# One transformer decoder on one core: value products of two units done together

## The chip, the cores and the metric

The kernel runs on one core of a Trainium2 chip. The time is that of the device, in microseconds (us), from the first instruction of the program to its last. The engines are named as in the profile: PE is TensorE (matmul; PEld its weight loads), DVE is VectorE, ACT is ScalarE, POOL is GpSimd, SP is SyncE, which starts the DMAs here. Each engine works through its own queue of instructions in order; they wait for one another by semaphores.

## The reference

Four attention blocks run one after the other over x (8 sequences of 256 tokens, 128 features) and a context (8 x 64 x 64): one with 16 heads and a gate, one with a single head, a decoder of six layers, and a last single-head block. Nearly all of the time goes to the six layers, and the change is in their self-attention. With `_ln` a layer norm and 16 heads of 64:

```python
def step(t, p):
    tn = _ln(t, norm_g, norm_b)
    t = _mha(tn, tn, skv, sq, sow, sob, tgt_mask) + t      # self-attention, 256 x 256 scores per head
    tn = _ln(t, norm_g, norm_b)
    t = _mha(src, tn, ckv, cq, cow, cob, src_mask) + t     # cross attention, 256 x 64 scores per head
    tn = _ln(t, pg, pb)
    t = t + (jax.nn.relu(tn @ w1 + b1) @ w2 + b2)
    return (t, None)

def _mha(s, t, kv_w, q_w, o_w, o_b, mask):
    k, v = jnp.split(s @ kv_w, 2, axis=-1)
    k, v, q = (_heads(k), _heads(v), _heads(t @ q_w))
    scores = jnp.einsum('bhqd,bhkd->bhqk', q, k) * D ** (-0.5)
    scores = jnp.where(mask[:, None] == 0, jnp.float32(-1000000000.0), scores)
    o = jnp.einsum('bhqk,bhkd->bhqd', jax.nn.softmax(scores, axis=-1), v)
    return o.transpose(0, 2, 1, 3).reshape(t.shape[0], t.shape[1], H * D) @ o_w + o_b
```

## The kernel before

The 2048 tokens are cut into four groups of 512 (two sequences each). A **unit** is one pair of heads of one sequence: two heads with 256 x 256 scores. A group has 8 head pairs and 2 sequences, so 16 units; a layer has 64, and units 2p and 2p+1 are the two sequences of one head pair. `schedule()` writes one list of steps, and every engine's program walks through that list and emits its own instructions of each step, so the list sets the order in every queue. Its main loop has one **iteration** k per unit, 384 in all, and some at the end to empty the pipeline. Sixteen iterations, one group in one layer, are called a **block** here, and s is the iteration within the block, from 0 to 15.

The steps of a unit are spread over iterations:

- `qk`: queries and keys of one head pair for both sequences, six 128x512 matmuls into two psum tiles (L588 to L590), for two units at once. ACT rounds them to a high part (L1104), DVE subtracts to get the low part (L1416). Their buffers are double. Before the change it stands in even iterations, for the pair of the next two.
- `sc`: the scores (L826), twelve matmuls into two psum tiles. DVE adds the mask and takes the negative maximum (L1437, four times), ACT the exponential with its sum (L1118, four times).
- `nm`, one iteration later: DVE's reciprocal (L1443), POOL's rescaling of the unit's tile (L1613, two halves).
- `tu`, two later: eight transposes (L838) into two psum tiles; ACT copies the first (L1124), DVE the second (L1447) to `pt`, which has two buffers.
- `va`, three later: value products (L856), one psum tile; ACT copies it to `oT` (L1128), which has two halves in turn.
- `op`, four later: two 128x128 matmuls (L870) that add the unit's part of the output projection to a psum tile held for the whole group.

The rest of a layer runs beside this as a **background chain** for the group whose self-attention is done. The chain is a generator; `tick()`, called twice in each iteration, takes one step from every open chain. It begins at s = 3. In a regular block it does the layer norm (statistics, Newton steps, L1354; transposes L740; ACT's output), the folded keys (L668, L669), the values of the cross attention (L692, L693, at s = 6; copied by DVE in L1271), and then four cross tiles. For a cross tile the scores (`cs`, L588 to L590 and L710) stand in the first tick of an odd iteration, ACT's exponential (`ce`, L1049) in the second, DVE's sums and POOL's rescaling (`cn`, L1576) in the first tick of the even iteration, the transposes (`ct`, L721) in the first tick of the next odd one, and the output products (`co`, L731) in its second. The four tiles' transposes are so at s = 9, 11, 13 and 15. Behind them come a layer norm, the feed-forward part (L895, L904, at s = 3 and 4 of the next block) and the next layer's norm. In the first block of each later layer there are also the products of cross-attention weights (L886), from s = 9 to 13.

All psum tiles come from one ring of eight banks (`Banks.take`): each take gets the next bank and waits for whoever empties what was in it. One bank is held for the output of the group, so mostly seven go round, and which tile waits for which depends on the number of takes between them. `Waits` leaves out a wait that the engine has already done.

Of the kernel before, what the change touches and what calls it, by code (L numbers as in the profile page):

```python
# [168 lines left out]
def schedule():  # L169
# [186 lines left out]
    qk(0)  # L356
    for n in range(GT):
        v(0, 0, n)
    for k in range(total + 4):
        slot, s = k // 16, k % 16  # L360
        l, g, u = where(k)
        if k < total:
            add("sc", l, u)
        if 1 <= k <= total:
            add("nm", *where(k - 1)[::2])
# [5 lines left out]
        if k >= 4:  # L371
            add("op", *where(k - 4)[::2])
        if 3 <= k < total + 3:
            add("va", *where(k - 3)[::2])
        if s == 3 and slot:
            back.start(cross(*where(k - 16)[:2], 4 if slot < NLAYER * NG else 2))
        if k < total:
            if k % 2 == 0 and k + 2 < total:
                qk(k // 2 + 1)
            if 3 <= s < 7:  # L380
                v(slot, 1, s - 3)
            if 11 <= s < 15 and slot + 1 < NLAYER * NG:
                v(slot + 1, 0, s - 11)
            if g == NG - 1 and l + 1 < NLAYER:
                if s == 0:
                    add("ld_self", l + 1)
                if s in (2, 9):
                    add("wv", l + 1, s // 9)
                if s in (7, 13):
                    add("sw", l + 1, s // 13)  # L390
                if s == 12:
                    add("ld_wo", l + 1, 0)
            if g == 0:
                if s == 4 and l:
                    add("ld_wo", l, 1)
                if s == (12 if l == 0 else 3):
                    add("ld_cross", l)
                if s == (13 if l == 0 else 9):
                    back.start(cross_weights(l))
                if s == 10 and l == 0:  # L400
                    back.start(cross(-1, 3, 4))
# [16 lines left out]
def decoder_kernel(nc, A, out):  # L418
# [3 lines left out]
    with ExitStack() as ctx:  # L422
# [10 lines left out]
        oT = sb("oT", [128, 2, SEQ])  # L433
# [149 lines left out]
        def tensor(pe):  # L583
# [258 lines left out]
            def va(l, u):  # L842
                g, hp, b = unit(u)
                T = T_of(l, u)
                ps, before = banks.take("va", l, u, free=("act_o", l, u))
                on.wait_ge(*at(*before))
                on.wait_ge(*at("act_tu", l, u))
                on.wait_ge(*at("act_v", l, g, hp // 4, 2 * b))
                for kt in range(2):
                    if kt:  # L850
                        on.wait_ge(*at("dve_v", l, g, hp // 4, 2 * b + 1))
                    for h in range(2):
                        if h:
                            on.wait_ge(*at("dve_tu", l, u))
                        e = slice(64 * (2 * hp + h), 64 * (2 * hp + h) + 64)
                        m = pe.matmul(ps[64 * h:64 * h + 64, 0:SEQ], V[:, 2 * b + kt, e],  # L856
                                      T[:, 512 * h + 256 * kt:512 * h + 256 * kt + 256], start=kt == 0, stop=kt == 1)
                m.then_inc(up("pe_va", l, u), 1)

            def op(l, u):  # L860
                g, hp, b = unit(u)
                if u % 16 == 0:
# [4 lines left out]
                ps, o = banks.at("out", l, g), oT[:, u % 2, :]  # L867
                for a in range(2):
                    c = 256 * b + 128 * a
                    m = pe.matmul(ps[:, c:c + 128], o[:, 128 * a:128 * a + 128], wo[:, hp, :], start=u % 16 == 0 and a == 0,  # L870
                                  stop=u % 16 == 15 and a == 1)
                m.then_inc(up("pe_op", l, u), 1)
                if u % 16 == 15:
                    banks.release("out", l, g)
# [91 lines left out]
        def scalar(act):  # L966
# [159 lines left out]
            def va(l, u):  # L1126
                on.wait_ge(*at("pe_va", l, u))
                act.copy(oT[:, u % 2, :], banks.at("va", l, u)[:, 0:SEQ]).then_inc(up("act_o", l, u), 1)  # L1128
# [34 lines left out]
        def vector(dve):  # L1163
# [285 lines left out]
            def op(l, u):  # L1449
                g = u // 16  # L1450
                if u % 16 == 15:
# [169 lines left out]
        def sync(sp):  # L1621
# [42 lines left out]
            def ld_wo(l, half):  # L1664
                on.wait_ge(*at("pe_op", l - 1, 48 + 8 * half + 7))
# [143 lines left out]
```

## Time and profile before

| | us |
|---|---|
| median of three runs (lowest to highest) | 3198.16 (3195.01 to 3205.92) |
| the profiled execution | 3202.99 |
| its span, first to last instruction | 3201.2 |
| PE busy | 2868.9 (90%) |
| DVE busy | 2287.3 (71%) |
| ACT busy | 1954.0 (61%) |
| POOL busy | 1237.4 (39%) |
| mean granted clock of PE | 0.949 |

The span is that of the profiled execution; it took 4.8 us more than the median of the runs. Busy is the time in which an engine has an instruction at work. A row of the timeline gives start, duration, engine, line, operation, the tiles written and read, and how many records it merges; in brackets stands idle time before it and what ended that. A float32 matmul shows as two records. The rows overlap, so the time of a group of matmuls is best taken from its start to the start of the next. The granted clock is the share of full speed that PE had; 1.0 is 2.4 GHz and 0.5 is 1.2 GHz.

### The profile page before, as it was taken

The page shows a single profiled execution, that of the slowest core. Times are in us where ns is not written, and L with a number is a line of the kernel's source. Part 1 is how long each engine was busy: PE and PEld are TensorE (multiplying, and loading weights), DVE is VectorE, ACT ScalarE, POOL GpSimd, SP SyncE. Part 2 cuts the span into 40 slices and gives each one's busy share as a digit, 9 for nine tenths or more (in the row PEclk, how much of TensorE's full clock was granted, in tenths as well). Part 3 has the DMA queues.
Part 4 walks back from the last instruction along what each step waited for, and adds up shares of the span by engine and source line. Part 5 has one row for each costly group of instructions (what it writes and reads, how often), then busy time and mean ns, then how long its engine had stood idle before and what let it go on. Part 6 is the DMA issues. An engine that isn't in the chain of part 4 may idle for free.

```text
span 3201.2 us, 56833 instructions
## 1 busy us (share of the span) xinstructions
PE 2868.9 (90%) x20986; PEld 2202.2 (69%) x20986; DVE 2287.3 (71%) x6947; ACT 1954.0 (61%) x5401; POOL 1237.4 (39%) x1083
## 2 busy tenths in 40 slices
PE   5688999899899899999899999999999999999985
PEld 3567767677677677677677777777777777677764
DVE  4677777767767777777777777777777777777665
ACT  3265566666666666666666666666666666666652
POOL 4333444443433443343443343343343353343331
PEclk7899899999999999999999999999999999999998
DMA  2000000000000000000000000000000000000000
GB/s 86 14 1 21 1 28 1 1 28 2 29 1 1 1 28 2 29 1 1 1 27 2 29 1 1 1 27 2 29 2 1 1 24 5 15 1 4 1 5 7
DMA packets 18868, 37.17 MB, mean 12 GB/s; under 512 B 2016, under 2 KB 9056, under 8 KB 18464
## 3 DMA queue, kind: packets, MB, share of 16 engines
q1 hardware_dynamic: 18592, 33.53, 3.2%
q8 instruction: 168, 2.75, 0.4%
q14 instruction: 108, 0.88, 0.1%
HBM read 32.47 MB, written 1.05 MB: 10 GB/s over the span
## 4 chain that ended last, share of the span: by engine, by line
PE 57%; DVE 23%; POOL 11%; ACT 6%; issue 1%; DVEq 0%; POOLq 0%
PE ps L856 7%; DVE work L1437 7%; PE ps L838 7%; PE ps L731 6%; PE ps L826 6%; POOL cwork L1576 5%; POOL work L1613 5%; PE ps L588 5%; PE ps L721 4%; PE ps L590 4%; PE ps L589 4%; PE ps L870 3%; PE ps L895 3%; PE ps L904 3%; ACT work L1118 2%; DVE lnbuf L1354 2%
## 5 line engine op out<-in xcount | busy, mean ns | idle before, releaser
L1613 POOL TENSOR_TENSOR work<-work,rden 128x512 f32<-128x512 f32 x768 | 784.1, 1042 | 1362.9 <-DVE rden L1443 1362.9
L1118 ACT ACTIVATE work<-work,nmx 128x256 f32<-128x256 f32 x1536 | 762.2, 497 | 542.8 <-DVE nmx L1437 541.5
L1437 DVE CUSTOM_DVE_ANT_0 work<-ps,maskb,rowscale 128x256 f32<-128x256 f32 x1536 | 650.0, 479 | 156.7 <-PE ps L826 155.6
L856 PE MATMUL ps<-pt,V 128*64 128x256 f32 x3072 | 421.6, 396 | 15.3 <-DVE C_lo L1252 14.4
L838 PE MATMUL ps<-ident,work 128*128 128x128 f32 x3072 | 426.4, 283 | 1.2 <-DVE Vp L1271 0.3
L838 PEld LDWEIGHTS ps<-ident,work 128*128 128x128 f32 x3072 | 354.9, 144 | 48.0 <-issue 15.8
L1416 DVE TENSOR_TENSOR qk_lo<-ps,qk_hi 128x512 fp32r<-128x512 f32 x384 | 258.3, 688 | 128.9 <-ACT qk_hi L1104 128.1
L1118 ACT ACTIVATION_READ_ACCUMULATOR work<-work,nmx 128x1 f32 x1536 | 287.1, 187 | 0.0
L1447 DVE COPY pt<-ps 128x512 f32<-128x512 f32 x384 | 257.4, 670 | 22.3 <-PE ps L838 18.0
L856 PEld LDWEIGHTS ps<-pt,V 128*64 128x64 f32 x3072 | 188.2, 137 | 121.4 <-DVE C_lo L1252 18.0
L826 PE MATMUL ps<-qk_hi 64*128 64x256 f32 x1536 | 262.8, 338 | 8.8 <-DVE lnbuf L1501 4.3
L1104 ACT CAST qk_hi<-ps 128x512 fp32r<-128x512 f32 x384 | 220.3, 593 | 38.3 <-PE ps L590 18.7
L870 PE MATMUL ps<-wo,oT 128*128 128x128 f32 x1536 | 241.5, 281 | 0.0
L1124 ACT COPY pt<-ps 128x512 f32<-128x512 f32 x384 | 220.8, 575 | 26.8 <-PE ps L838 26.1
L731 PEld LDWEIGHTS ps<-Vp,cpt 128*128 128x128 f32 x1792 | 216.8, 195 | 28.7 <-issue 20.1
L826 PEld LDWEIGHTS ps<-qk_hi 64*128 64x128 f32 x1536 | 148.9, 190 | 122.8 <-issue 83.5
L731 PE MATMUL ps<-Vp,cpt 128*128 128x128 f32 x1792 | 227.6, 281 | 4.5 <-DVE t L1410 3.5
L1576 POOL TENSOR_TENSOR cwork<-cwork,crec 128x1024 f32<-128x1024 f32 x106 | 201.8, 1904 | 69.3 <-DVE crec L1294 69.3
L826 PE MATMUL ps<-qk_lo,qk_hi 64*128 64x256 f32 x1536 | 221.7, 284 | 0.0
L826 PE MATMUL ps<-qk_hi,qk_lo 64*128 64x256 f32 x1536 | 221.0, 283 | 0.0
L1128 ACT COPY oT<-ps 128x256 f32<-128x256 f32 x384 | 142.4, 371 | 117.2 <-PE ps L856 116.6
L870 PEld LDWEIGHTS ps<-wo,oT 128*128 128x128 f32 x1536 | 209.9, 198 | 0.6 <-issue 0.5
(220 smaller groups left out, 5601.9 us busy)
## 6 DMA issues: line engine op xcount, KB each, us to landing
wo<-in_wo SPq DMA_DIRECT2D x12, 256.0 KB, 2.6
stage<-in_cqT SPq DMA_DIRECT2D x6, 512.0 KB, 3.6
stage<-in_co SPq DMA_DIRECT2D x6, 512.0 KB, 5.4
w<-in_w SPq DMA_DIRECT2D x12, 256.0 KB, 2.8
stage<-in_wq SPq DMA_DIRECT2D x5, 512.0 KB, 5.0
stage<-in_wk SPq DMA_DIRECT2D x5, 512.0 KB, 5.9
stage<-in_wv SPq DMA_DIRECT2D x5, 512.0 KB, 6.9
wo<-in_mask SPq DMA_DIRECT2D x8, 256.0 KB, 2.7
```

The source lines that it names most:

```text
L731: m = pe.matmul(ps[:, 0:DM], cpt[:, 128 * hp:128 * hp + 128], Vp[:, i // 2, hp, :], start=hp == 0, stop=hp == NHP - 1)
L826: m = pe.matmul(pair[h][:, 256 * a:256 * a + 256], ql[p, hp % 2, 0, q], kl[p, hp % 2, 1, k], start=i == 0, stop=i == 2)
L838: m = pe.transpose(ps[:, 256 * kt + 128 * a:256 * kt + 128 * a + 128], P4[:, a, h, 128 * kt:128 * kt + 128], ident[:, :])
L856: m = pe.matmul(ps[64 * h:64 * h + 64, 0:SEQ], V[:, 2 * b + kt, e], T[:, 512 * h + 256 * kt:512 * h + 256 * kt + 256], start=kt == 0, stop ...
L870: m = pe.matmul(ps[:, c:c + 128], o[:, 128 * a:128 * a + 128], wo[:, hp, :], start=u % 16 == 0 and a == 0, stop=u % 16 == 15 and a == 1)
L1118: e = act.activation(P4[:, a, h, :], P4[:, a, h, :], ACT.Exp, bias=nmx[:, x, c:c + 1], scale=-1.0, accum_out=den[:, x, c:c + 1])
L1124: act.copy(T_of(l, u)[:, 0:512], banks.at("tu", l, u, 0)[:, :]).then_inc(up("act_tu", l, u), 1)
L1416: dve.tensor_tensor(qk_lo[:, hp % 2, i, :], ps[:, :], f(qk_hi[:, hp % 2, i, :]), ALU.subtract).then_inc(up("dve_qk", l, g, hp, i), 1)
L1437: k = dve.tensor_tensor_reduce(P4[:, a, h, :], ps[:, 256 * a:256 * a + 256], maskb[:, n, :], rowscale[:, n:n + 1], BIG, ALU.add, ALU.min, ...
L1447: dve.tensor_copy(T_of(l, u)[:, 512:1024], banks.at("tu", l, u, 1)[:, :]).then_inc(up("dve_tu", l, u), 1)
L1576: pool.tensor_tensor(P3, P3, crec[:, x, :].unsqueeze(2).to_broadcast([128, NH, NCTX]), ALU.mult).then_inc(up("pool_cn", l, g, i), 1)
L1613: pool.tensor_tensor(P4[:, a, :, :], P4[:, a, :, :], r, ALU.mult).then_inc(up("pool_nm", l, u, a), 1)
```

## The change

Value products and output step now run once for two units, the two sequences of one head pair. `va` takes one psum tile for both and fills its two halves; ACT copies all of it, 128x512, with one instruction; `oT` is one buffer of 512 columns; `op` has four matmuls in place of two calls of two. In the list, `va` stands in every even iteration right behind that iteration's scores, ahead of the reciprocal and the first tick, for the units four and three iterations back. `op` stands in every odd iteration, for the units five and four back. `qk` moves from even to odd iterations and reaches one iteration further ahead (`qk(1)` is added ahead of the loop). The waits of DVE and SP for the last `op` of a group go by the new numbering.

```diff
     total = NLAYER * NG * 16
     qk(0)
+    qk(1)
@@
         if k < total:
             add("sc", l, u)
+        if k >= 4 and k % 2 == 0:
+            add("va", *where(k - 4)[::2])
         if 1 <= k <= total:
             add("nm", *where(k - 1)[::2])
@@
             add("tu", *where(k - 2)[::2])
-        if k >= 4:
-            add("op", *where(k - 4)[::2])
-        if 3 <= k < total + 3:
-            add("va", *where(k - 3)[::2])
+        if k >= 5 and k % 2:
+            add("op", *where(k - 5)[::2])
@@
-            if k % 2 == 0 and k + 2 < total:
-                qk(k // 2 + 1)
+            if k % 2 and k + 3 < total:
+                qk((k + 3) // 2)
@@
-        oT = sb("oT", [128, 2, SEQ])
+        oT = sb("oT", [128, 2 * SEQ])
@@
             def va(l, u):
-                g, hp, b = unit(u)
-                T = T_of(l, u)
+                g, hp, _ = unit(u)
                 ps, before = banks.take("va", l, u, free=("act_o", l, u))
                 on.wait_ge(*at(*before))
+                for b in range(2):
+                    T = T_of(l, u + b)
+                    on.wait_ge(*at("act_tu", l, u + b))
+                    on.wait_ge(*at("act_v", l, g, hp // 4, 2 * b))
+                    for kt in range(2):
+                        if kt:
+                            on.wait_ge(*at("dve_v", l, g, hp // 4, 2 * b + 1))
+                        for h in range(2):
+                            if h:
+                                on.wait_ge(*at("dve_tu", l, u + b))
+                            e = slice(64 * (2 * hp + h), 64 * (2 * hp + h) + 64)
+                            m = pe.matmul(ps[64 * h:64 * h + 64, SEQ * b:SEQ * b + SEQ], V[:, 2 * b + kt, e],
+                                          T[:, 512 * h + 256 * kt:512 * h + 256 * kt + 256], start=kt == 0, stop=kt == 1)
                 m.then_inc(up("pe_va", l, u), 1)
@@
-                for a in range(2):
-                    c = 256 * b + 128 * a
-                    m = pe.matmul(ps[:, c:c + 128], o[:, 128 * a:128 * a + 128], wo[:, hp, :], start=u % 16 == 0 and a == 0,
-                                  stop=u % 16 == 15 and a == 1)
+                ps = banks.at("out", l, g)
+                for a in range(GT):
+                    c = slice(128 * a, 128 * a + 128)
+                    m = pe.matmul(ps[:, c], oT[:, c], wo[:, hp, :], start=hp == 0 and a == 0, stop=hp == NHP - 1 and a == GT - 1)
                 m.then_inc(up("pe_op", l, u), 1)
@@
-                act.copy(oT[:, u % 2, :], banks.at("va", l, u)[:, 0:SEQ]).then_inc(up("act_o", l, u), 1)
+                act.copy(oT[:, :], banks.at("va", l, u)[:, :]).then_inc(up("act_o", l, u), 1)
```

Where this moves instructions is shown at three places. Lines below the one that was added count one or two more in the changed kernel. The first is PE's queue in the odd iteration 9 of a block, from the unit's transposes to the next scores, before:

```order
L838 MATMUL ps<-ident,work 128x128 x8
L870 MATMUL ps<-wo,oT 128x128 x2
L856 MATMUL ps<-pt,V 64x256 x4
L731 MATMUL ps<-Vp,cpt 128x128 x8
L826 MATMUL ps<-qk_hi 128x256 x2
```

and now:

```order
L839 MATMUL ps<-ident,work 128x128 x8
L872 MATMUL ps<-wo,oT 128x128 x4
L589 MATMUL ps<-tn_hi,wqk_hi 128x512
L590 MATMUL ps<-tn_lo,wqk_hi 128x512
L591 MATMUL ps<-tn_hi,wqk_lo 128x512
L589 MATMUL ps<-tn_hi,wqk_hi 128x512
L590 MATMUL ps<-tn_lo,wqk_hi 128x512
L591 MATMUL ps<-tn_hi,wqk_lo 128x512
L732 MATMUL ps<-Vp,cpt 128x128 x8
L827 MATMUL ps<-qk_hi 128x256 x2
```

The value products have left the iteration, the output step is twice as long, and the projection stands between it and the cross output products L731. The second is PE's queue in the even iteration 10 that follows, from its last score matmuls to the next scores, before:

```order
L826 MATMUL ps<-qk_hi,qk_lo 128x256 x2
L838 MATMUL ps<-ident,work 128x128 x8
L870 MATMUL ps<-wo,oT 128x128 x2
L856 MATMUL ps<-pt,V 64x256 x4
L588 MATMUL ps<-tn_hi,wqk_hi 128x512
L589 MATMUL ps<-tn_lo,wqk_hi 128x512
L590 MATMUL ps<-tn_hi,wqk_lo 128x512
L588 MATMUL ps<-tn_hi,wqk_hi 128x512
L589 MATMUL ps<-tn_lo,wqk_hi 128x512
L590 MATMUL ps<-tn_hi,wqk_lo 128x512
L826 MATMUL ps<-qk_hi 128x256 x2
```

and now:

```order
L827 MATMUL ps<-qk_hi,qk_lo 128x256 x2
L858 MATMUL ps<-pt,V 64x256 x8
L839 MATMUL ps<-ident,work 128x128 x8
L827 MATMUL ps<-qk_hi 128x256 x2
L827 MATMUL ps<-qk_lo,qk_hi 128x256 x2
```

Output step and projection have left it, and the value products of two units stand ahead of the transposes. The third is DVE's queue from the first cross tile at s = 7 to the scores of iteration 8 (`ISA` is the mask and maximum), before:

```order
L1280 TENSOR_REDUCE cmx<-ps 128x8
L1285 TENSOR_TENSOR cwork<-ps,cmx 128x512
L1280 TENSOR_REDUCE cmx<-ps 128x8
L1285 TENSOR_TENSOR cwork<-ps,cmx 128x512
L1447 COPY pt<-ps 128x512
L1437 ISA work,nmx<-ps,maskb,rowscale 128x256
```

and now:

```order
L1281 TENSOR_REDUCE cmx<-ps 128x8
L1286 TENSOR_TENSOR cwork<-ps,cmx 128x512
L1281 TENSOR_REDUCE cmx<-ps 128x8
L1286 TENSOR_TENSOR cwork<-ps,cmx 128x512
L1448 COPY pt<-ps 128x512
L1417 TENSOR_TENSOR qk_lo<-ps,qk_hi 128x512 x2
L1438 ISA work,nmx<-ps,maskb,rowscale 128x256
```

The low parts of the projection, which stood behind the scores of iteration 8, now stand ahead of them.

## Rows read from the trace of the kernel before

**Rows 1.** Page, busy per engine; one block: us, PE, PEld, DVE, ACT, POOL, clock.
```profile
PE 2868.9 (90%) x20986; PEld 2202.2 (69%) x20986; DVE 2287.3 (71%) x6947; ACT 1954.0 (61%) x5401; POOL 1237.4 (39%) x1083
...
1292.60:1411.37 118.77, 109.75 (x806) 83.62 (x805) 86.63 (x269) 76.11 (x215) 46.49 (x41) 0.97 0.06 20
```

**Rows 2.** What PE waited for in that block: us in total, times, longest.
```profile
PE ps L588 <- DVE Vp L1271: 3.7, 1, 3.7
PE ps L740 <- DVE lnbuf L1354: 2.5, 1, 2.5
PE ps L721 <- POOL cwork L1576: 2.1, 4, 0.9
```

**Rows 3.** Timeline of PE, iterations 9 and 10 of that block: start, us, records.
```profile
1362.54 1.09 PE L721 MATMUL ps<-ident,cwork 128*128 128x128 f32 x8 [0.88 <-POOL cwork L1576]
1363.39 0.48 PE L588 MATMUL ps<-C_hi,tn_hi 128*128 128x512 f32 x1
...
1365.33 1.04 PE L838 MATMUL ps<-ident,work 128*128 128x128 f32 x8
1366.20 0.61 PE L870 MATMUL ps<-wo,oT 128*128 128x128 f32 x4
1366.74 1.08 PE L856 MATMUL ps<-pt,V 128*64 128x256 f32 x8
1367.76 2.05 PE L731 MATMUL ps<-Vp,cpt 128*128 128x128 f32 x16
1369.74 0.39 PE L826 MATMUL ps<-qk_hi 64*128 64x256 f32 x2
...
1370.65 1.09 PE L838 MATMUL ps<-ident,work 128*128 128x128 f32 x8
...
1373.13 0.50 PE L588 MATMUL ps<-tn_hi,wqk_hi 128*128 128x512 f32 x1
...
1374.71 0.38 PE L826 MATMUL ps<-qk_hi 64*128 64x256 f32 x2
...
1376.57 1.09 PE L721 MATMUL ps<-ident,cwork 128*128 128x128 f32 x8 [0.88 <-POOL cwork L1576]
```

**Rows 4.** Timeline of DVE and POOL in iteration 10.
```profile
1370.74 0.48 DVE L1437 CUSTOM_DVE_ANT_0 work<-ps,maskb,rowscale 128x256 f32<-128x256 f32 x1 [0.60 <-PE ps L826]
...
1372.36 0.17 DVE L1443 RECIPROCAL rden<-den 128x4 f32<-128x4 f32 x1
...
1374.75 1.38 DVE L1416 TENSOR_TENSOR qk_lo<-ps,qk_hi 128x512 fp32r<-128x512 f32 x2 [0.28 <-ACT qk_hi L1104]
...
1372.62 2.04 POOL L1613 TENSOR_TENSOR work<-work,rden 128x512 f32<-128x512 f32 x2 [6.70 <-DVE rden L1443]
1374.61 1.90 POOL L1576 TENSOR_TENSOR cwork<-cwork,crec 128x1024 f32<-128x1024 f32 x1
```

**Rows 5.** Page, costliest groups: busy us, mean ns, idle before.
```profile
L870 PE MATMUL ps<-wo,oT 128*128 128x128 f32 x1536 | 241.5, 281 | 0.0
L1124 ACT COPY pt<-ps 128x512 f32<-128x512 f32 x384 | 220.8, 575 | 26.8 <-PE ps L838 26.1
...
L1128 ACT COPY oT<-ps 128x256 f32<-128x256 f32 x384 | 142.4, 371 | 117.2 <-PE ps L856 116.6
```

**Rows 6.** Iteration 6: timelines of DVE and PE; clock behind PE's two longest waits.
```profile
1341.85 0.17 DVE L1443 RECIPROCAL rden<-den 128x4 f32<-128x4 f32 x1
...
1345.27 1.40 DVE L1271 COPY Vp<-ps 64x512 f32<-64x512 f32 x2
...
1346.72 0.79 PE L588 MATMUL ps<-wv_hi,tn_hi 128*128 128x512 f32 x1 [3.67 <-DVE Vp L1271]
...
1304.40:1309.30 4.90, 4.90 (x25) 3.46 (x25) 3.50 (x14) 3.21 (x10) 3.17 (x3) 0.65 0.06 15
1346.72:1350.00 3.28, 3.28 (x7) 2.15 (x7) 3.17 (x6) 0.00 (x0) 0.00 (x0) 0.50 0.36 86
```

**Rows 7.** PE's waits at the cross transposes in a block with cross-weight products, 1168.2 to 1292.6.
```profile
PE ps L721 <- POOL cwork L1576: 1.1, 2, 0.9
```

More of the change, by code:

```diff
@@ L842, in va @@
             def va(l, u):
-                g, hp, b = unit(u)
-                T = T_of(l, u)
+                g, hp, _ = unit(u)
                 ps, before = banks.take("va", l, u, free=("act_o", l, u))
                 on.wait_ge(*at(*before))
[L847 to L857, printed above, removed]
+                for b in range(2):
[11 more added lines that the diff above has]
+                                          T[:, 512 * h + 256 * kt:512 * h + 256 * kt + 256], start=kt == 0, stop=kt == 1)
                 m.then_inc(up("pe_va", l, u), 1)
             def op(l, u):
-                g, hp, b = unit(u)
-                if u % 16 == 0:
+                g, hp, _ = unit(u)
+                if hp == 0:
                     ps, before = banks.take("out", l, g, free=("dve_out", l, g), hold=True)
@@ L866, in op @@
                 on.wait_ge(*at("act_o", l, u))
-                ps, o = banks.at("out", l, g), oT[:, u % 2, :]
-                for a in range(2):
-                    c = 256 * b + 128 * a
-                    m = pe.matmul(ps[:, c:c + 128], o[:, 128 * a:128 * a + 128], wo[:, hp, :], start=u % 16 == 0 and a == 0,
-                                  stop=u % 16 == 15 and a == 1)
+                ps = banks.at("out", l, g)
+                for a in range(GT):
+                    c = slice(128 * a, 128 * a + 128)
+                    m = pe.matmul(ps[:, c], oT[:, c], wo[:, hp, :], start=hp == 0 and a == 0, stop=hp == NHP - 1 and a == GT - 1)
                 m.then_inc(up("pe_op", l, u), 1)
-                if u % 16 == 15:
+                if hp == NHP - 1:
                     banks.release("out", l, g)
@@ L1450, in op @@
                 g = u // 16
-                if u % 16 == 15:
+                if u % 16 == 14:
                     tv = t[:, GT * g:GT * g + GT, :]
@@ L1664, in ld_wo @@
             def ld_wo(l, half):
-                on.wait_ge(*at("pe_op", l - 1, 48 + 8 * half + 7))
+                on.wait_ge(*at("pe_op", l - 1, 48 + 8 * half + 6))
                 load_wo(l, half)
```

## The prediction

> **What bounds the kernel now.** I read the busy shares of the page first, then one regular block of 16 iterations (1292.60 to 1411.37 us of the trace, 118.77 us long): the busy time per engine, what TensorE waited for, and then TensorE's queue row by row. TensorE is busy for 90% of the span and for 109.75 of 118.77 us of the block; no other engine comes near [rows 1]. So the block is TensorE's own work plus 9.0 us of waits: above all 3.7 us in iteration 6, 2.5 us in iteration 2 and four waits of together 2.1 us at the cross transposes L721 [rows 2]. The last four are small but decisive here: they mean that in iterations 9, 11, 13 and 15 TensorE is just ahead of a chain through the other engines. In this stretch it is the chain that sets the pace, and any TensorE work saved on its far side only lengthens the wait.
>
> The chain [rows 3, 4]: the scores of iteration 10 start at 1369.74. VectorE can begin on them at 1370.74 (L1437), reaches the reciprocal L1443 at 1372.36, GpSimd rescales the unit from 1372.62 for 2.04 us (L1613), then the cross tile from 1374.61 for 1.90 us (L1576), and the transposes L721 follow at 1376.57. From the start of the even iteration's scores to the transposes: 6.83 us, whatever TensorE does in between. TensorE itself needs 4.97 us for the even iteration (1369.74 to 1374.71) and 0.95 us for the next scores, so it waits 0.88 us. The period of a cross tile is therefore the odd iteration from its transposes to the next scores (1362.54 to 1369.74, 7.20 us) plus the fixed 6.83 us.
>
> **Part 1: TensorE's work as such.** The matmuls are the same ones. The 128x128 output matmuls and the value products are only grouped by two; per pair of iterations one group of each kind goes away, and with it the switches around it. The output step took 0.54 us for 4 records (1366.20 to 1366.74) where the transposes, 8 records of the same shape, took 0.87 (1365.33 to 1366.20) [rows 3], so two merged cost about 0.87 instead of 1.08, 0.2 us less. The value products took 1.02 us; merged I allow 1.87 instead of 2.04. Some 0.3 us a pair, 192 pairs: at most 60 us, and only where TensorE is the last to be ready.
>
> **Part 2: ScalarE's copy.** 384 copies of 371 ns become 192 of the size that L1124 does in 575 ns [rows 5]: 142 us become 110. ScalarE loses 32 us of work that hides behind TensorE, so nothing on the path. The output step waits for a longer copy, but it now stands one iteration later, behind scores and transposes (over 1.8 us, [rows 3]); if that cover were gone, 192 x 0.2 = 39 us. The Trainium skill (Perfetto Trace Analysis, Optimizing Scalar/DVE Operations) says that grouping pays where such an engine is saturated, and that splitting may help where it is not saturated but makes others wait. By that rule merging would cost those 39 us; the row shows ScalarE at 61% and no idle time before the output matmuls L870 [rows 1, 5], so I leave it at 0.
>
> **Part 3: where things now stand.** The value products leave the odd iteration for the even one, and the query/key projection (two psums, L588 to L590) leaves the even one for the odd one. In the odd iteration of a cross tile, between the transposes and the next scores, TensorE loses 1.02 (value) and 0.54 (output), and gains 0.87 (output of two) and 1.58 (projection, 1373.13 to 1374.71): +0.89 us by the rows. Part of the 1.58 is the switch to the scores, which the cross output already pays; without it about +0.65. I take +0.75. In the even iteration TensorE now has scores 0.91, values 1.87 and transposes 1.1, some 3.9 us instead of 4.97, but the chain of 6.83 us stays: the microsecond saved is waited for, and the wait at L721 grows from 0.88 to about 2 us. Each of the four tiles of a block costs 0.75: **+3.0 us** a block. ScalarE's projection copies now also stand ahead of the cross exponential; it then ends just before the even scores start, so it is not late.
>
> **Part 4: the other half of the block**, from the scores of iteration 0 to the first cross transposes, takes 1362.54 - 1292.60 = 69.9 us (1292.60 is where the window of [rows 1] begins). I followed the queues with the durations of the trace; what comes out are estimates. Iterations 0 to 3: VectorE's low parts of the projection (L1416, 1.38 us, [rows 4]) stood between the two halves of the layer norm's statistics and now stand behind the norm, which therefore comes about 1.5 us sooner. Counted from the scores of 0: VectorE starts on these at 1.0, has the statistics by about 5.5, the scores of 1 (1.62 us, 1370.74 to 1372.36) by 7.1, the norm (3.42 us from the reciprocal at 1341.85 to 1345.27, [rows 6]) by 10.6, and only then the copy of unit 15's second half, by 11.3. TensorE comes to that half of the value products at 3.9 + 4.3 + 0.9 + 0.9 = 10.0: a wait of 1.3. ScalarE's norm output follows behind the exponentials of 2, by about 16.8, where TensorE stands at the feed-forward from 14.7: a wait of 2.1. These two replace the wait of 2.5 us in iteration 2 and the 4.9 us at a granted clock of 0.65 behind it, about 1.7 us lost [rows 2, 6]. With the groups that are gone: -1.6 us. Iterations 6 to 8: VectorE is solid from the scores of 6 on: norm, values of the cross attention (L1271, twice), scores of 7, the cross tile, and now the low parts (1.38 us) ahead of the scores of 8 instead of behind them. The 3.7 us wait in front of L588 goes, since that psum is now one that the scores free; one of about 3 us in front of the scores of 7 comes, since theirs is now the one that L1271 frees; and the first cross transposes wait about 4 us. Net +0.5. Together **-1.1 us**. Bounds: -3.1 if the new waits of iterations 2 and 3 stay away, +1.4 if the low parts are paid in full and the 2 us wait drops the clock.
>
> **Part 5: the clock.** After the 3.67 us wait the granted clock of the next 3.28 us was 0.50, that is 1.2 GHz [rows 6], 1.6 us lost. After the 2.5 us wait it was 0.65 in the mean over 4.9 us; after 0.88 us the transposes took 0.85 us, full speed [rows 3]. The new wait of about 4 us lies in front of transposes that are on the path: +1.5 us. The old 3.7 us one had the same loss, which is in the 69.9 us; the new wait before the scores of 7 is covered by VectorE being later still. The two waits of about 2 us are between a row that lost nothing (0.88) and one that did (2.5): 0 to 1.0 each, I take 0.25. **+2.0 us**, between 0.8 and 3.5.
>
> **Sum.** +3.0 - 1.1 + 2.0 = +3.9 us in a regular block. 17 of the 24 blocks are such. In five (the first of each later layer) cross-weight products fill the even iterations, and TensorE waits at only two of the four transposes [rows 7]; there the shorter even iteration pays, and I take +0.9. The first two blocks run beside the first block's cross attention; 0. So 17 x 3.9 + 5 x 0.9 = 71 us. On the profiled execution's own 3203.0 us (span 3201.2) that is 3274; the median of the runs is 4.8 us lower, so **3270 us**.
>
> **Rivals.** (a) TensorE, busy 90%, is the bound everywhere, and its fewer switches are the result: -0.25 to -0.3 us x 192, about -50 us, **3150**. For it: the busy share, and the blocks with cross-weight products. Against it: the waits at L721 in all four tiles of a regular block. It decides if GpSimd's cross rescale is done before TensorE has ended the even iteration, that is if the chain were under 4.9 us instead of 6.83. The Trainium skill (Perfetto Trace Analysis, Identifying the Most-Contended Engine) has one optimize the engine of highest occupancy first; by that rule this rival is the result, while the rows here end TensorE's waits by GpSimd. Chance 0.10.
> (b) The first half gains its full 3.1 us and the clock loses only 0.8: +0.7 a block, 17 x 0.7 = 12 us at most, the merged groups giving some of it back elsewhere: within 10 us of the median, **3200**. Chance 0.07.
> (c) VectorE's solid stretch from iteration 6 to 8 is worse: the low parts are fully paid (+1.4 in place of -1.1) and every wait of 2 us costs 1 us: 3.0 + 1.4 + 3.5 = 7.9, x 17 = 134 us, **3330**. It decides if the first transposes of a block wait more than 5 us. Chance 0.13.
> (d) The forecast, 0.70.
>
> **Numbers.** Faster by over 0.3% (about what a measurement of this kernel can tell from no change, 10 us): (a) and a little of (b), 0.12. Same: 0.06. Slower: (c), (d): 0.82. The range takes in (b) and (c) and leaves out (a): 3200 to 3330.
>
> **What would show it.** In the profile after: waits of TensorE at the cross transposes of about 2 us, GpSimd ending them, and 4 us at the first of a block; TensorE's busy share below 90%; the wait in front of the value projection L588 gone and one in front of the scores of iteration 7 in its place; the odd iteration 7.9 to 8.1 us from transposes to scores; ScalarE's copies near 110 us. It would be wrong if L721 waited no longer than before, or if the even iteration's chain were shorter than 6.8 us.

## The result, and the profile after

The changed kernel takes 3241.01 us (median of four runs, 3240.41 to 3243.24), the one before 3197.14 us: a ratio of 1.0133, 95% interval 1.0114 to 1.0153. It is slower by 44 us. The forecast was slower, at 3270 us, with a range of 3200 to 3330; the sign and the mechanism hold, the size was 29 us too large.

The page of the changed kernel first (busy time, share of the span, instructions), then the waits of TensorE over the whole span (engine, line, releaser: us in total, times, longest), and last the copy of the values among the groups by line (line, engine, tiles, count | busy, mean ns | idle before). Line numbers are one or two higher than before.

```profile
PE 2828.1 (87%) x20986; PEld 2217.1 (68%) x20986; DVE 2295.3 (71%) x6947; ACT 1937.3 (60%) x5209; POOL 1235.4 (38%) x1083
...
PE ps L722 <- POOL cwork L1577: 181.1, 92, 9.4
PE ps L827 <- DVE Vp L1272: 50.0, 19, 2.6
PE ps L896 <- ACT lnbuf L1080: 33.3, 23, 1.5
PE ps L858 <- DVE pt L1448: 19.1, 23, 1.4
...
L1129 ACT COPY oT<-ps 128x512 f32<-128x512 f32 x192 | 108.1, 563 | 7.6 <-PE ps L858 7.6
```

Beside [rows 1]: TensorE is busy for 41 us less, and yet the profiled span is 38 us longer (3239.4 us against 3201.2). The wait at the cross transposes (L721 before, L722 after) has grown; the trace of before has this row, and under it the waits that the change took away:

```profile
PE ps L721 <- POOL cwork L1576: 78.8, 87, 9.5
PE ps L588 <- DVE Vp L1271: 73.5, 20, 3.8
PE ps L740 <- DVE lnbuf L1354: 58.5, 23, 3.7
```

The wait at the cross transposes has grown by 102 us. Two others have gone or nearly so (L588, for VectorE's copy of the cross values, and L740, for the norm), and three have come (L827, L896, L858). Summed over all waits, TensorE is idle for 79 us more (span less busy time) and busy for 41 us less: that is the 38 us by which the span is longer.

The block that answers to [rows 1, 2]: one regular block from the scores of iteration 0 to those of the next block, cut at the first cross transposes (us, busy time and records of PE, PEld, DVE, ACT, POOL, granted clock), then the waits of TensorE in it.

```profile
1299.41:1421.91 122.50, 109.25 (x805) 85.46 (x804) 87.23 (x269) 75.36 (x207) 46.39 (x41) 0.94 0.06 19
1299.41:1367.51 68.10, 59.63 (x441) 45.19 (x441) 52.55 (x177) 44.43 (x127) 26.68 (x25) 0.95 0.10 34
1367.51:1421.91 54.40, 49.63 (x364) 40.28 (x364) 34.69 (x92) 30.93 (x81) 19.71 (x17) 0.94 0.00 1
...
PE ps L722 <- POOL cwork L1577: 7.1, 4, 2.4
PE ps L827 <- DVE Vp L1272: 2.6, 1, 2.6
PE ps L896 <- ACT lnbuf L1080: 1.5, 1, 1.5
PE ps L858 <- DVE pt L1448: 0.8, 1, 0.8
PE ps L693 <- ACT oT L1129: 0.6, 1, 0.6
```

118.77 us have become 122.50. The first part (69.94 us before) is 1.84 us shorter, the part with the four tiles (48.83 before) is 5.57 us longer. The row of the four waits says 7.1 us where [rows 2] had 2.1.

The same two iterations as in [rows 3], on TensorE:

```profile
1367.51 1.97 PE L722 MATMUL ps<-ident,cwork 128*128 128x128 f32 x8 [2.37 <-POOL cwork L1577]
...
1371.77 1.04 PE L839 MATMUL ps<-ident,work 128*128 128x128 f32 x8
1372.65 1.06 PE L872 MATMUL ps<-wo,oT 128*128 128x128 f32 x8
1373.46 0.47 PE L589 MATMUL ps<-tn_hi,wqk_hi 128*128 128x512 f32 x1
...
1374.92 1.95 PE L732 MATMUL ps<-Vp,cpt 128*128 128x128 f32 x16
1376.80 0.39 PE L827 MATMUL ps<-qk_hi 64*128 64x256 f32 x2
...
1377.71 1.95 PE L858 MATMUL ps<-pt,V 128*64 128x256 f32 x16
1379.58 1.09 PE L839 MATMUL ps<-ident,work 128*128 128x128 f32 x8
1380.61 0.39 PE L827 MATMUL ps<-qk_hi 64*128 64x256 f32 x2
...
1383.64 1.37 PE L722 MATMUL ps<-ident,cwork 128*128 128x128 f32 x8 [2.06 <-POOL cwork L1577]
```

The even iteration (1376.80 to 1380.61) now takes 3.81 us instead of 4.97, and yet its transposes come 6.84 us after its scores, where they came 6.83 after before: what was saved is waited for. The odd iteration, from its transposes (1367.51) to the next scores (1376.80), takes 9.29 us instead of 7.20. The transposes themselves took 1.97 us for eight records where [rows 3] has 1.09: a slow clock. The windows behind three of the four waits (us, busy times, clock as the third last number):

```profile
1367.51:1369.13 1.62, 1.62 (x8) 1.62 (x9) 0.00 (x0) 0.88 (x3) 1.62 (x2) 0.50 0.00 0
...
1383.64:1387.00 3.36, 3.36 (x14) 2.56 (x15) 0.22 (x1) 1.75 (x5) 1.94 (x2) 0.60 0.02 5
1400.59:1402.00 1.41, 1.41 (x11) 1.31 (x11) 0.48 (x3) 1.41 (x7) 0.85 (x1) 1.00 0.00 0
```

Behind the waits of 2.37 and 2.06 us TensorE runs at a granted clock of 0.50 and 0.60, that is mostly at 1.2 GHz; behind the one of 1.36 us it runs at 2.4 GHz.

### The profile page after: what moved, and what is told of

It is laid out like the page before. It is cut to its first block, busy times and chain, and to the rows that moved or that the text cites. A ratio compares the mean times of both kernels' runs of the same rounds, so it can differ in the third digit from the quotient of the medians.

```text
span 3239.4 us, 56590 instructions
## 1 busy us (share of the span) xinstructions
PE 2828.1 (87%) x20986; PEld 2217.1 (68%) x20986; DVE 2295.3 (71%) x6947; ACT 1937.3 (60%) x5209; POOL 1235.4 (38%) x1083
## 4 chain that ended last, share of the span: by engine, by line
PE 51%; DVE 27%; POOL 12%; ACT 7%; issue 1%; DVEq 0%; POOLq 0%
DVE work L1438 7%; PE ps L732 5%; POOL work L1614 5%; PE ps L839 5%; POOL cwork L1577 5%; PE ps L589 5%; PE ps L590 5%; PE ps L591 5%; PE ps L827 4%; PE ps L722 4%; PE ps L872 4%; ACT work L1119 3%; PE ps L858 3%; PE ps L896 3%; PE ps L905 3%; DVE qk_lo L1417 3%
## 5 line engine op out<-in xcount | busy, mean ns | idle before, releaser
L839 PE MATMUL ps<-ident,work 128*128 128x128 f32 x3072 | 416.4, 278 | 8.3 <-DVE C_lo L1253 6.7
L858 PE MATMUL ps<-pt,V 128*64 128x256 f32 x3072 | 389.9, 388 | 19.1 <-DVE pt L1448 19.1
L839 PEld LDWEIGHTS ps<-ident,work 128*128 128x128 f32 x3072 | 346.2, 142 | 85.4 <-issue 57.6
L827 PE MATMUL ps<-qk_hi 64*128 64x256 f32 x1536 | 264.2, 340 | 53.8 <-DVE Vp L1272 50.0
L858 PEld LDWEIGHTS ps<-pt,V 128*64 128x64 f32 x3072 | 208.0, 137 | 139.7 <-DVE pt L1448 29.3
L722 PE MATMUL ps<-ident,cwork 128*128 128x128 f32 x848 | 143.2, 323 | 182.0 <-POOL cwork L1577 181.1
L1281 DVE TENSOR_REDUCE cmx<-ps 128x8 f32<-128x512 f32 x224 | 153.7, 686 | 205.6 <-PE ps L711 188.9
L722 PEld LDWEIGHTS ps<-ident,cwork 128*128 128x128 f32 x848 | 111.9, 163 | 204.5 <-POOL cwork L1577 202.0
L827 PEld LDWEIGHTS ps<-qk_hi 64*128 64x128 f32 x1536 | 149.2, 191 | 146.2 <-issue 72.0
L732 PE MATMUL ps<-Vp,cpt 128*128 128x128 f32 x1792 | 220.3, 276 | 4.1 <-DVE hT L1390 2.4
L827 PE MATMUL ps<-qk_lo,qk_hi 64*128 64x256 f32 x1536 | 222.5, 286 | 0.0
L827 PE MATMUL ps<-qk_hi,qk_lo 64*128 64x256 f32 x1536 | 221.5, 284 | 0.0
```

The lines of the kernel that those rows point to most:

```text
L722: m = pe.transpose(ps[:, 128 * c:128 * c + 128], P[:, a:a + 128], ident[:, :])
L732: m = pe.matmul(ps[:, 0:DM], cpt[:, 128 * hp:128 * hp + 128], Vp[:, i // 2, hp, :], start=hp == 0, stop=hp == NHP - 1)
L827: m = pe.matmul(pair[h][:, 256 * a:256 * a + 256], ql[p, hp % 2, 0, q], kl[p, hp % 2, 1, k], start=i == 0, stop=i == 2)
L839: m = pe.transpose(ps[:, 256 * kt + 128 * a:256 * kt + 128 * a + 128], P4[:, a, h, 128 * kt:128 * kt + 128], ident[:, :])
L858: m = pe.matmul(ps[64 * h:64 * h + 64, SEQ * b:SEQ * b + SEQ], V[:, 2 * b + kt, e], T[:, 512 * h + 256 * kt:512 * h + 256 * kt + 256], sta ...
```

## Theories and experiments

**Theory A**, that of the prediction: a tile's period is a chain of about 6.83 us from the even scores to the transposes, plus what TensorE does from there to the next scores. The change made the second part longer (the projection) and the first no shorter. **Theory B**: the merged steps themselves cost, by a longer copy or a longer-held psum, and the projection's place does not matter. The clock is a cost of its own that either could bring.

### The projection back, all else as changed

```
-    qk(1)
@@
-            if k % 2 and k + 3 < total:
-                qk((k + 3) // 2)
+            if k % 2 == 0 and k + 2 < total:
+                qk(k // 2 + 1)
```

> The changed kernel with the query/key projection back in the even iterations, where it stood before; value products and output step stay merged and stay where the change put them. Theory A (what TensorE does in the odd iteration between a cross tile's transposes and the next scores is paid in full, what it does in the even one is covered by the chain of 6.83 us): the odd iteration loses the projection again, 1.4 to 1.6 us, and is 0.7 to 0.8 us shorter than in the kernel before; the even one grows to 5.3 us, and the wait at the transposes falls to about 0.5 us, too short to bring the half clock. Four tiles: -3.0 us a block against the kernel before, and up to -1.8 in the rest of the block; times 17, with some 10 us from the other blocks: 3120 us (3105 to 3150), faster than both kernels. Theory B (the merged copy and output step are what costs, and the place of the projection does not matter): 3230 to 3245 us, as the changed kernel.

Measured: 3119.98 us, a ratio to the kernel before of 0.9754 (0.9731 to 0.9778). That is faster than both, as A has it. TensorE in the tile of iteration 10, and its waits in that block:

```profile
1333.49 0.39 PE L826 MATMUL ps<-qk_hi 64*128 64x256 f32 x2
...
1338.70 0.39 PE L826 MATMUL ps<-qk_hi 64*128 64x256 f32 x2
...
1340.34 0.87 PE L721 MATMUL ps<-ident,cwork 128*128 128x128 f32 x6 [0.66 <-POOL cwork L1576]
...
PE ps L721 <- POOL cwork L1576: 1.3, 2, 0.7
```

The even iteration is 5.21 us long (1333.49 to 1338.70), longer than in either kernel, and its transposes still come after 6.85 us (1340.34): the projection is free there.

### The projection alone

The kernel before, with the opposite of the edit above and nothing else.

> The kernel before with only the projection moved into the odd iterations, one pair further ahead; value products and output step stay single and where they stood. Theory A: the odd iteration of a tile pays the projection, +1.4 to +1.6 us, four times: +6 us a block; the wait at the transposes grows from 0.88 to about 2.4 us, and at two tiles of a block the half clock behind it costs about 1.5 us each: +3. With -0.5 to +0.5 in the rest of the block, about +8.5 us x 17 = +145: 3320 us (3285 to 3350). Theory B: within 10 us of the kernel before.

Measured: 3316.44 us, ratio 1.0371 (1.0342 to 1.0401): 3.7% for the move of one step from an even iteration to an odd one. Waits in a regular block:

```profile
PE ps L722 <- POOL cwork L1577: 8.4, 4, 2.8
PE ps L693 <- DVE Vp L1272: 3.9, 1, 3.9
```

So one part of the change costs more than the whole change, and the rest of it (value products and output step) gives most of that back. The two parts nearly add: +117 us for the projection alone and -79 for the rest alone make +38, and both together measured +44. B is out as the main cause.

### Filling the wait

```
-                on.wait_ge(*at("pool_cn", l, g, i))
...
+                    if half == 0:
+                        for c in range(8):
+                            pe.transpose(ps[:, 128 * (c % 4):128 * (c % 4) + 128], ident[:, :], ident[:, :])
+                        on.wait_ge(*at("pool_cn", l, g, i))
```

> The changed kernel with eight extra 128x128 transposes of the identity (about 0.87 us; what they write is overwritten by the real ones) ahead of TensorE's wait for GpSimd at the cross transposes. If the half clock behind the waits of 2.37 and 2.06 us is a cost of its own (about 3.0 us a block), shortening the idle stretch to 1.5 and 1.2 us gives it back: -3.0 x 17 = -51, and some +10 us in blocks where TensorE does not wait there: 3200 us (3185 to 3215). If the slow stretch has another cause (GpSimd or VectorE working beside it), the eight are merely hidden: 3241 to 3260 us.

Measured: 3192.74 us, ratio 0.998 (0.9969 to 0.9991): 896 transposes that nobody needs make the changed kernel 48 us faster. The idle stretch ahead of the first real transposes is down to 1.34 us, and the clock behind it and behind the next tile's stays at 1.00 (first the timeline, then the windows):

```profile
1358.08 1.09 PE L721 MATMUL ps<-ident 128*128 128x128 f32 x8
1360.52 1.09 PE L725 MATMUL ps<-ident,cwork 128*128 128x128 f32 x8 [1.34 <-POOL cwork L1580]
...
1360.52:1363.20 2.68, 2.68 (x16) 2.01 (x17) 0.62 (x1) 1.48 (x4) 1.94 (x2) 1.00 0.03 6
1375.18:1377.90 2.72, 2.72 (x16) 2.05 (x17) 0.65 (x1) 1.65 (x5) 1.95 (x2) 1.00 0.03 6
```

This kernel also gives the odd iteration's price without the clock: from the transposes at 1360.52 to the next scores at 1368.34 it is 7.82 us, 0.62 more than before; with the slow clock it was 9.29. The part of this block with the four tiles takes 51.36 us, where the changed kernel took 54.40 (the window as above):

```profile
1360.52:1411.88 51.36, 49.66 (x389) 40.71 (x389) 34.59 (x92) 30.73 (x81) 19.71 (x17) 1.00 0.01 1
```

### The tiles one iteration later

Each later group's cross chain is started at `s == 4` instead of `s == 3`, so that the tiles change from the odd to the even iterations. (The last block's chains stay.)

> The changed kernel with each later group's cross chain started one iteration later, so that the cross tiles stand in the even iterations, beside the merged value products, and the projection and the output step stand in the odd iterations without a tile. Theory A: from the scores that start the chain to the transposes TensorE now has 4.5 us (scores, transposes, output, projection) + 0.95 (scores) + 1.9 (values) = 7.3 us of work, over 6.83: no wait at the transposes, so TensorE sets the pace of a tile, 12.6 us for a pair of iterations against 14.3 before: -6.6 us a block against the kernel before; the layer norms and feed-forward of the rest of the block move too, +-2. x 17: 3085 us (3050 to 3140). A theory by which the merged steps themselves are slow, wherever the tile stands: 3230 to 3250 us.

Measured: 3121.40 us, ratio 0.9758 (0.9735 to 0.9781). The merged steps are not slow in themselves. In a tile of this kernel, TensorE, and below it GpSimd:

```profile
1349.86 1.95 PE L858 MATMUL ps<-pt,V 128*64 128x256 f32 x16
1351.73 1.09 PE L722 MATMUL ps<-ident,cwork 128*128 128x128 f32 x8
...
1348.94 1.90 POOL L1577 TENSOR_TENSOR cwork<-cwork,crec 128x1024 f32<-128x1024 f32 x1
```

GpSimd is done at 1350.84, TensorE comes to the transposes at 1351.73: no wait. My 3085 us was too good by 36: the pair of iterations takes 13.9 us (iterations 12 and 13, 9.01 + 4.91), not 12.6, because the second half of the tiles also holds value projections that I had left out.

### Moved, but not merged

Two value products one behind the other in the even iterations and two output steps in the odd ones, each with psum, copy and semaphore of its own.

> Every step stands in the iteration where the change puts it, but nothing is merged: in the even iterations the value products of the two units one behind the other, each with a psum and a ScalarE copy of its own, in the odd ones the two output steps one behind the other, and the projection in the odd ones. Theory A: the move is what costs, and the merging gives back a little TensorE time: 0.2 us in each odd iteration of a tile and 0.1 to 0.3 us a pair where TensorE is late, 0.8 to 2 us a block; without it 3265 us (3250 to 3285), slower than the changed kernel. Theory B (the merged copy or output step costs): 3200 to 3225 us.

Measured: 3208.47 us, ratio 1.0017 (1.0006 to 1.0029). This is B's number, 33 us below the changed kernel, and a miss for A as I had sized it. But the rows do not give B's reason. Two output steps behind each other take the same 1.06 us as the merged one (0.81 to the next step's start in both); the even iteration takes 3.80 and 3.81 us. What differs is the clock, a mean of 0.955 over the span against 0.939. The same kernel, two blocks apart, has the same wait at the same place with two outcomes:

```profile
1126.37 1.55 PE L724 MATMUL ps<-ident,cwork 128*128 128x128 f32 x8 [2.06 <-POOL cwork L1579]
...
1374.10 1.09 PE L724 MATMUL ps<-ident,cwork 128*128 128x128 f32 x8 [2.06 <-POOL cwork L1579]
...
1374.10:1376.90 2.80, 2.80 (x16) 2.05 (x17) 0.70 (x2) 1.66 (x5) 1.94 (x2) 1.00 0.03 6
1126.30:1129.10 2.80, 2.73 (x13) 2.12 (x13) 0.00 (x0) 1.82 (x6) 2.01 (x3) 0.60 0.00 0
...
1377.78 1.06 PE L873 MATMUL ps<-wo,oT 128*128 128x128 f32 x8
```

The first of these iterations took 13.1 us, the second 11.6. At this place (iteration 11 of the 15 regular blocks from the third to the 22nd) the changed kernel had the slow clock 14 times, this one 8 times. Over the whole trace an estimate can be made of what the clock costs: half of TensorE's busy time in the stretches whose granted clock is 0.50 (eight transposes took 1.97 us in such a stretch and 1.09 at 1.00). It gives 163 us for the changed kernel and 120 for this one, most of the difference in iteration 7. Idle time is 411 us and 417 us; what remains, TensorE's work at full speed, is 2665 us merged and 2674 unmerged. By this estimate merging saves some 8 us of work, and the unmerged kernel is faster by its clock. Why it keeps the higher clock more often is not shown; two more kernels below bear on the price of merging.

### One longer copy, or two

ScalarE's copy made as two of 256 columns, the first two output matmuls waiting for the first.

> The changed kernel with ScalarE's one copy of both units' values made as two of 256 columns each, and the output step's first two matmuls waiting for the first only. If the longer copy costs the output step 0.2 us each time, this gives up to 192 x 0.2 = 39 us back: 3205 us. If the copy is hidden behind scores and transposes, ScalarE is busy for some 30 us more and nothing else changes: 3241 us (3235 to 3250).

Measured: 3242.39 us, ratio 1.0128 (1.0112 to 1.0143), the changed kernel's time. The copy is hidden. The only wait of TensorE for it is one of 0.6 us in a block, ahead of the values of the cross attention (L693 in the waits of the block above), and right behind those TensorE waits 2.63 us for VectorE anyway; with the copy split it was 0.7 us. The Trainium skill (Perfetto Trace Analysis, Optimizing Scalar/DVE Operations) says that on an engine that isn't saturated, breaking up an instruction may help where it makes another engine wait. Here the one wait was off the path, and the split gave nothing.

### Half an iteration later, with the projection in either place

The chains started at the head of iteration 4 rather than in the second half of iteration 3. A tile's transposes then stand at the end of the odd iteration instead of right behind its scores. Once with the projection in the odd iterations (the changed kernel), once with it in the even ones.

```
+        if s == 4 and 0 < slot < NLAYER * NG:
+            back.start(cross(*where(k - 16)[:2], 4))
@@
-        if s == 3 and slot:
+        if s == 3 and slot == NLAYER * NG:
```

> The changed kernel itself, projection in the odd iterations, with only the cross chains started half an iteration later, so that the projection stands ahead of the tile's transposes and not behind them. Theory A (it is not the odd iteration as such that pays, but what stands between the transposes and the next scores): no wait at the transposes (3.8 + 1.0 + 1.1 + 1.1 + 1.6 = 8.6 us of work against the chain of 6.83), no half clock there, TensorE sets the pace: -7 us a block against the changed kernel, 3115 us (3085 to 3145). A theory by which the projection in the odd iteration costs through VectorE and ScalarE (its low parts stand ahead of the even scores): 3230 to 3260 us, as the changed kernel.

> The kernel of e1_projection_back (projection in the even iterations, the rest as changed) with each later group's cross chain started half an iteration later: the transposes of a tile then stand at the end of the odd iteration, behind scores, transposes and output step, instead of right behind the scores. Theory A: by then TensorE has 5.2 + 1.0 + 1.1 + 1.1 = 8.4 us of work since the even scores, more than the chain of 6.83 us, so the 0.67 us waits of the four tiles go; -1.5 to -2 us a block if the layer norms of the rest of the block come out as before: 3090 us (3070 to 3125). If VectorE's steps of the tile, which now stand ahead of the even scores, lengthen the chain by their 2.7 us, the waits stay or grow: 3130 to 3170 us.

Measured: 3070.73 us for the first, ratio 0.9591 (0.9573 to 0.9609), the fastest kernel of this study, 14 us below the range that I had allowed (why so much was not taken apart); 3229.16 us for the second, ratio 1.0086 (1.0068 to 1.0104), the case of the lengthened chain, but far above what I had given for it: a miss. In the first (GpSimd, then TensorE) the transposes follow the work ahead of them without a wait, and in the whole block one wait of 0.5 us for GpSimd's cross rescale is left:

```profile
1324.11 1.90 POOL L1579 TENSOR_TENSOR cwork<-cwork,crec 128x1024 f32<-128x1024 f32 x1 [1.74 <-DVE crec L1297]
...
1326.57 1.04 PE L724 MATMUL ps<-ident,cwork 128*128 128x128 f32 x8
...
PE ps L724 <- POOL cwork L1579: 0.5, 1, 0.5
```

In the second, VectorE and TensorE at the same place:

```profile
1373.04 1.39 DVE L1418 TENSOR_TENSOR qk_lo<-ps,qk_hi 128x512 fp32r<-128x512 f32 x2 [0.63 <-ACT qk_hi L1106]
1374.34 1.21 DVE L1294 TENSOR_REDUCE csum<-cwork 128x16 f32<-128x1024 f32 x1
1375.58 0.25 DVE L1296 RECIPROCAL crec<-csum 128x16 f32<-128x16 f32 x1
...
1375.91 1.90 POOL L1578 TENSOR_TENSOR cwork<-cwork,crec 128x1024 f32<-128x1024 f32 x1 [4.19 <-DVE crec L1296]
...
1377.87 0.55 PE L723 MATMUL ps<-ident,cwork 128*128 128x128 f32 x3 [1.27 <-POOL cwork L1578]
```

The sum of the cross tile (csum) now stands in VectorE's queue behind the low parts of the projection, and these wait for ScalarE's copy of a projection that TensorE makes at the end of the even iteration. From the even scores (1365.97) to the transposes it is 11.9 us, and TensorE waits again. I had added 2.7 us to the chain for VectorE's own steps and overlooked that they now wait for the projection. The four combinations:

| | projection in even iterations | projection in odd ones (as changed) |
|---|---|---|
| transposes right behind the odd scores | 3120 us | 3241 us |
| transposes at the end of the odd iteration | 3229 us | 3071 us |

The same move of the projection costs 121 us in one row and gains 158 in the other: it must stand ahead of the transposes, and not ahead of what they wait for.

### Is merging worth anything, and is the later start?

> The kernel of e7_half_later with nothing merged (two value products with a psum and a copy each, two output steps, as in e5_move_without_merge). In e7 TensorE waits at none of the later tiles, so here TensorE's own work sets the pace and the merging should show if it is worth anything. If merging saves the 0.3 us a pair that the prediction allowed: 3071 + 192 x 0.3 = 3128 us (3110 to 3140). If the rows of e5 hold (even iteration of a tile 3.80 us unmerged against 3.81 merged, iteration 13 10.84 against 10.85): 3071 us (3062 to 3085).

> The kernel before with only the cross chains of the later groups started half an iteration later; projection in the even iterations. If the later start alone makes the gain of e7 (TensorE has enough work between the even scores and the transposes): 3090 to 3130 us. If, as in e6, VectorE's sum over the cross tile stands behind the low parts of the projection, and these wait for TensorE's projection at the end of the even iteration, the chain from the even scores to the transposes is about 11.9 us instead of 6.83, and TensorE, with some 10.7 us of work, waits again: 3200 to 3250 us, no gain.

Measured: the fastest kernel with nothing merged takes 3072.63 us, ratio 0.9609 (0.9587 to 0.9631), the same as merged (3070.73). The kernel before with only the later start takes 3194.56 us, ratio 0.9993 (0.9983 to 1.0004): no change, a few us under my span. Neither the merging nor the later start alone brings the gain. The later start brings 170 us when the steps stand where the change puts them, and next to nothing when they stand where they were. Whether the projection's move alone would do for that, with value products and output step left at their old places, no run shows.

## Why the prediction was right, and where its terms were off

**What bounds the kernel** held. At the tile of iteration 11 the chain from the even scores to the transposes is 6.83 us before, 6.84 in the changed kernel, and 6.85, 6.84, 6.84 and 6.83 with the projection back, the projection alone, the filled wait and the unmerged steps, while TensorE's own even iteration in these ranged from 3.4 to 5.2 us. Only at a block's first tile did the chain grow, to 7.16 us in the changed kernel: there the low parts of the projection, now ahead of the scores, keep VectorE until 1.34 us after these have started.

**Part 1** (at most 60 us for fewer switches). The prices were close: output of two 0.81 us where I had 0.87, value products of two 1.87 (1377.71 to 1379.58) as allowed. That is 0.44 us a pair where I had some 0.3, and by the estimate of the clock above (128 us before, 163 after) TensorE's work at full speed fell by 76 us, more than the 60. The cause was wrong: unmerged steps that stand next to each other take nearly as long as merged ones, and the fastest kernel is as fast unmerged. What saves the switch is the neighbourhood.

**Part 2** (ScalarE's copy, 0) held: 108.1 us of copies against 142.4 in [rows 5], and no difference when the copy was split. The one wait for it that came, 0.6 us, is covered by the longer one behind it.

**Part 3** (+0.75 for the odd iteration) measured +0.62, at full clock in the kernel with the filled wait (7.82 against 7.20). That is just under the lower of the two row prices, 0.65. Four tiles: +2.5 instead of +3.0.

**Part 4** (-1.1 for the rest of the block) measured -1.8 in the block shown. Each wait came where the prediction put it, at a smaller size: 0.84 us for VectorE's copy (I had 1.3), 1.5 for ScalarE's norm output (2.1), 2.63 ahead of the scores of iteration 7 (3). The first cross transposes waited 2.37, not 4: behind the wait of 2.63 us TensorE ran the start of iteration 7 at half clock, came later itself, and so waited less:

```profile
1351.23:1354.50 3.27, 3.27 (x18) 2.92 (x19) 3.21 (x7) 0.13 (x1) 0.00 (x0) 0.50 0.36 95
```

VectorE was also not solid up to the scores of iteration 8, as I had it: ahead of the low parts it stood idle for 1.07 us until ScalarE had made the high ones. The sizes were followed through four queues, and nothing tested them one by one.

**Part 5** (+2.0 for the clock) was too small: 1.47 us at the tile of iteration 9 (9.29 against 7.82), and in all 54.40 - 51.36 = 3.0 us against the kernel with the filled wait. I had given 1.5 us to the first transposes and 0.25 to each of two waits of about 2 us; both the 2.37 and the 2.06 us waits cost the full 1.5, and the later ones, of 1.35 us, nothing.

**Sum of a regular block.** +2.5 - 1.8 + 3.0 = +3.7 us in the block shown; +3.4 in the mean over the thirteen regular blocks from the sixth to the 22nd, where +3.9 was predicted. That the misses nearly cancel is luck. The five blocks with cross-weight products came out at +1.2 (predicted +0.9).

**The step that failed** is the count: 17 blocks at the full price and 0 for the first two. These thirteen and five blocks add 43.9 + 6.1 = 50.0 us; the start, the first four blocks, the last two and the end together took off 11.8, where the sum had 4 x 3.9 = +15.6. That is 27 of the 33 us by which the sum of 71 us missed the 38 us between the two spans. The largest piece is the second block, 7.8 us shorter. From its iteration 10 on, the tiles' transposes stand in the even iterations. Iteration 14 of that block, before and after:

```profile
422.38:434.17 11.79, 10.25 (x74) 8.16 (x73) 9.31 (x30) 7.16 (x19) 4.51 (x4) 1.00 0.01 1
...
417.19:426.19 9.00, 9.00 (x72) 7.06 (x71) 8.27 (x28) 6.15 (x17) 3.92 (x4) 1.00 0.01 2
```

Before, TensorE waited 1.54 us at the transposes there and had the projection behind them; now the value products fill the wait and the projection is gone to the next iteration, which grew by 0.7 us. It is the same mechanism with the opposite sign, and the kernel with the tiles one iteration later made it so in every later block. But iterations 12 to 15, with two of these tiles, gained only 3.4 of the 7.8 us. The rest lies ahead of them, where other waits changed (one of 3.51 us in iteration 2 went, one of 3.83 at the end of iteration 8 fell to 0.74, one of 5.13 in iteration 3 came), and no run has taken it apart. The third and fourth blocks, which the sum counted at 3.9 each, grew by 1.9 us together. I had looked at one kind of block and put 0 for the other without following its queue. What shortened the last two blocks and the end, by 1.3 and 5.1 us, is open too.

**Rivals.** (a), TensorE as the bound, is what happened at the last tiles of the second block, but not in the regular ones. (b) did not come: the rest of the block gained 1.8 us, not 3.1, and the clock lost 3.0, not 0.8. Nor did (c): the first transposes waited 2.4 us, and 5 were needed.

## What to carry to other kernels

Where an engine joins a chain at one point of a loop, cut the loop there: what it does ahead of the join is free up to the chain's length, what it does behind it is paid in full, so one step moved across the join changed the time by 121 us. But ask also what in the chain waits for that step: ahead of the join in both places, the same step cost 158 us where the chain had to wait for it. Follow every kind of block in which the join stands elsewhere, not only the commonest. And when a change lengthens a wait, look for what follows it on the trace: here the slow clock behind the waits cost about as much as the moved work (3.0 and 2.5 us a block), and useless work in the wait got it back, 48 us in all.

## What the runs showed of the hardware

The length of a wait did not settle the clock behind it. At 2.06 us the same transposes in the same kernel ran at 1.00 in one block and at 0.60 in another (1.09 and 1.55 us for eight). In the changed kernel 1.35 us never cost anything, and 2.06 and 2.37 nearly always did. Which of the engine's earlier work decides between them stays open; the runs only show that with the waits filled the clock stayed at 1.00 at both tiles shown, behind idle stretches of 1.34 and 1.04 us, and in the last two blocks of that kernel even behind 3.04 us.
